# Routed experts of a four-stage fp32 block: no staging copies of the weights, and a second product in two precisions by token half

## What was changed

The middle steps are written out, so every matmul names its expert's slice of e1 and e2, and the copies into e1s and e2s are gone. The first token half (even k) keeps the second product in high and low parts, with eh and el now two deep each and in other buffers. The second half (odd k) has no such parts: hp goes into one plain fp32 product with the unsplit weights e2raw, with 64 result rows instead of 128. ScalarE and VectorE order their work anew, and wb is four deep instead of two. At the end each sum is copied once into acc as plain fp32, and one plain fp32 product with wuraw takes the place of three fp32r products.

```diff
-        wuh = place("C", "wuh", [P, D], FP32R)
-        wul = place("C", "wul", [P, D], FP32R)
...
-        e1s = [place("C", f"e1s{n}", [P, 2, HID], FP32R) for n in range(2)]
-        e2s = [place("C", f"e2s{n}", [P, 2, LAT], FP32R) for n in range(2)]
+        e2 = place("C", "e2", [P, NE, 2, LAT], FP32R)
...
-        wb = [place("D", f"wb{n}", [P, T], FP32) for n in range(2)]
+        wb = [place("D", f"wb{n}", [P, T], FP32) for n in range(NWB)]
+        acc = place("D", "acc", [P, T], FP32)
+        eh = [ph[n][:, :] for n in range(2)]
+        el = [pl[n][:, :] for n in range(2)]
         sq = [place("D", f"sq{n}", [P, HALF], FP32)[:, :] for n in range(4)]
         hp = [place("D", f"hp{n}", [P, HALF], FP32)[:, :] for n in range(4)]
-        eh = [place("D", f"eh{n}", [P, HALF], FP32R)[:, :] for n in range(4)]
-        el = [place("D", f"el{n}", [P, HALF], FP32R)[:, :] for n in range(4)]
...
-        def expert_halves(eng, step):
-            for k in range(4):
-                step(k, k // 2, k, True)
-            with eng.Fori(1, NE // 2 - 2) as i:
-                for u in range(4):
-                    step(4 * i + u, 2 * i + u // 2, u, False)
-            for k in range(2 * NE - 8, 2 * NE):
-                step(k, k // 2, k % 4, False)
-        def within(k):
-            return not isinstance(k, int) or k < 2 * NE
+        HALVES = 2 * NE
+        ROWS = (P, LAT)
...
-            def spread(e, n, first):
-                if not first:
-                    sp.wait_ge(S["scaled"], 2 * (e - 1))
-                sp.dma_start(wb[n][:, :], wrow[bass.ds(e, 1), :].broadcast_to((P, T))).then_inc(S[f"wb_in{n}"], 16)
-            spread(0, 0, True)
-            spread(1, 1, True)
-            with sp.Fori(1, NE // 2) as i:
-                spread(2 * i, 0, False)
-                spread(2 * i + 1, 1, False)
+            for e in range(NE):
+                if e >= NWB:
+                    sp.wait_ge(S["scaled"], 2 * (e - NWB + 1))
+                sp.dma_start(wb[e % NWB][:, :], wrow[e:e + 1, :].broadcast_to((P, T))).then_inc(S[f"wb_in{e % NWB}"], 16)
...
-            low(wul[:, :], wuraw[:, :], wuh[:, :], 6, "moe_low")
-            low(e2[:, :, 1, :], e2raw[:, :, :], e2[:, :, 0, :], 7, "moe_low")
+            low(e2[:, :, 1, :], e2raw[:, :, :], e2[:, :, 0, :], 6, "moe_low")
...
-            def scale(k, e, u, first):
-                if u % 2 == 0:
-                    pool.wait_ge(S[f"wb_in{u // 2}"], 8 * (e - u // 2) + 16)
+            for k in range(HALVES):
+                e, u = k // 2, k % 4
+                if k % 2 == 0:
+                    pool.wait_ge(S[f"wb_in{e % NWB}"], 16 * (e // NWB) + 16)
                 pool.wait_ge(S["drained"], drained(MOE0) + 2 * k + 1)
-                pool.tensor_tensor(hp[u], hp[u], half(wb[u // 2][:, :], u % 2), ALU.mult).then_inc(S["scaled"], 1)
-            expert_halves(pool, scale)
+                pool.tensor_tensor(hp[u], hp[u], half(wb[e % NWB][:, :], k % 2), ALU.mult).then_inc(S["scaled"], 1)
...
-            copy(wuh[:, :], wuraw[:, :], "moe_high")
...
-            def rectify(k, u, first):
+            def expert_high(k):
+                act.wait_ge(S["scaled"], k + 1)
+                if k >= 4:
+                    act.wait_ge(S["expert_sum"], k - 3)
+                copy(eh[k // 2 % 2], hp[k % 4], "expert_high")
+            for k in range(HALVES):
                 act.wait_ge(S["filled"], MOE0 + 2 * k + 1)
-                if not first:
+                if k >= 4:
                     act.wait_ge(S["drained"], drained(MOE0) + 2 * (k - 4) + 1)
-                act.activation(sq[u], gates_of[u % 2], ACT.Relu).then_inc(S["rectified"], 1)
-            def square(k, u):
+                act.activation(sq[k % 4], gates_of[k % 2], ACT.Relu).then_inc(S["rectified"], 1)
                 act.wait_ge(S["rectified"], k + 1)
-                act.activation(sq[u], sq[u], ACT.Square).then_inc(S["squared"], 1)
-            def expert_scalar(k, e, u, first):
-                v, fresh = (u + LEAD) % 4, first and u + LEAD < 4
-                if within(k + LEAD):
-                    rectify(k + LEAD, v, fresh)
-                act.wait_ge(S["scaled"], k + 1)
-                if not first:
-                    act.wait_ge(S["expert_low"], k - 3)
-                    act.wait_ge(S["expert_sum"], k - 3)
-                copy(eh[u], hp[u], "expert_high")
-                if within(k + LEAD):
-                    square(k + LEAD, v)
-            for k in range(LEAD):
-                rectify(k, k, True)
-                square(k, k)
-            expert_halves(act, expert_scalar)
+                act.activation(sq[k % 4], sq[k % 4], ACT.Square).then_inc(S["squared"], 1)
+                if k % 2 == 0 and k:
+                    expert_high(k - 2)
+            expert_high(HALVES - 2)
             for h in range(2):
-                act.wait_ge(S["expert_sum"], 2 * NE)
-                copy(half(ah, h), bank[4 + h], "acc_high")
+                act.wait_ge(S["expert_sum"], HALVES - 1 + h)
+                copy(half(acc[:, :], h)[0:ROWS[h], :], bank[4 + h][0:ROWS[h], :], "acc_ready")
...
-            def stage_in(e, n, first):
-                if not first:
-                    dve.wait_ge(S["filled"], MOE0 + 4 * (e - 1))
-                dve.tensor_copy(e1s[n][:, :, :], plain(e1[:, bass.ds(e, 1), :, :].rearrange("p o a b -> p (o a) b")))\
-                   .then_inc(S["stage_in"], 1)
-            def stage_out(e, n, first):
-                if not first:
-                    dve.wait_ge(S["expert_sum"], 2 * (e - 1))
-                dve.tensor_copy(e2s[n][:, :, :], plain(e2[:, bass.ds(e, 1), :, :].rearrange("p o a b -> p (o a) b")))\
-                   .then_inc(S["stage_out"], 1)
-            dve.wait_ge(S["e1_low"], 4)
-            dve.wait_ge(S["moe_low"], 7)
-            for n in range(2):
-                stage_in(n, n, True)
-                stage_out(n, n, True)
...
-            def hidden(k, u, first):
+            def expert_low(k):
+                dve.wait_ge(S["expert_high"], k // 2 + 1)
+                if k >= 4:
+                    dve.wait_ge(S["expert_sum"], k - 3)
+                sub(el[k // 2 % 2], hp[k % 4], eh[k // 2 % 2], "expert_low")
+            for k in range(HALVES):
+                u = k % 4
                 dve.wait_ge(S["squared"], 2 + k + 1)
                 dve.wait_ge(S["filled"], MOE0 + 2 * k + 2)
-                if not first:
-                    dve.wait_ge(S["expert_high"], k - 3)
-                    dve.wait_ge(S["expert_low"], k - 3)
+                if k >= 4:
+                    dve.wait_ge(S["expert_sum"], k - 3)
                 dve.tensor_tensor(hp[u], sq[u], ups[u], ALU.mult).then_inc(S["drained"], 2)
-            def expert_vector(k, e, u, first):
-                if u % 2 and within(k + 2) and not (first and u == 1):
-                    stage_out(e + 1, 1 - u // 2, False)
-                dve.wait_ge(S["expert_high"], k + 1)
-                if not first:
-                    dve.wait_ge(S["expert_sum"], k - 3)
-                sub(el[u], hp[u], eh[u], "expert_low")
-                if within(k + LEAD):
-                    hidden(k + LEAD, (u + LEAD) % 4, first and u + LEAD < 4)
-                if u % 2 == 0 and within(k + 6):
-                    stage_in(e + 3, 1 - u // 2, False)
-            for k in range(LEAD):
-                hidden(k, k, True)
-                if k == 1:
-                    stage_in(2, 0, False)
-            expert_halves(dve, expert_vector)
-            for h in range(2):
-                dve.wait_ge(S["acc_high"], h + 1)
-                sub(half(al, h), bank[4 + h], half(ah, h), "acc_low")
+                if k % 2 == 0 and k:
+                    expert_low(k - 2)
+            expert_low(HALVES - 2)
...
-            def gates_ups(k, e, u, first):
-                if u % 2 == 0:
-                    pe.wait_ge(S["stage_in"], e + 1)
+            def gates_ups(k):
+                e, u = k // 2, k % 4
                 for m in range(2):
-                    if m == 0 and not (first and u < 2):
+                    if m == 0 and k >= 2:
                         pe.wait_ge(S["rectified"], k - 1)
                     elif m:
-                        pe.wait_ge(S["drained"], drained(MOE0) - 1 + (0 if first else 2 * (k - 3)))
+                        pe.wait_ge(S["drained"], drained(MOE0) - 1 + (2 * (k - 3) if k >= 4 else 0))
                     o = ups[u] if m else gates_of[u % 2]
-                    pe.matmul(o, e1s[u // 2][:, m, :], half(xlh[:, :], u % 2), start=True, stop=False)
-                    pe.matmul(o, e1s[u // 2][:, m, :], half(xll[:, :], u % 2), start=False, stop=True).then_inc(S["filled"], 1)
+                    pe.matmul(o, e1[:, e, m, :], half(xlh[:, :], k % 2), start=True, stop=False)
+                    pe.matmul(o, e1[:, e, m, :], half(xll[:, :], k % 2), start=False, stop=True).then_inc(S["filled"], 1)
             def shared_out(q):
```

(68 more changed lines are left out.)

## The computation

```python
B, S, EMB = (4, 256, 256)
LAT, HID = (64, 128)
E, K = (16, 8)
SCALE = 2.5
...
b, s, d = x.shape
x2 = x.reshape(-1, d)
shared = x2 @ sw1.T * _sqrelu(x2 @ swg.T) @ sw2.T
xl = x2 @ Wdown.T
probas = jax.nn.sigmoid(x2 @ Wg.T)
_, idx = jax.lax.top_k(probas + biases, K)
p = jnp.take_along_axis(probas, idx, axis=-1)
p = p / p.sum(-1, keepdims=True) * SCALE
T = x2.shape[0]
w_dense = jnp.zeros((T, E), x2.dtype).at[jnp.arange(T)[:, None], idx].add(p)
acc = jnp.zeros_like(xl)
for e in range(E):
    ye = xl @ rw1[e].T * _sqrelu(xl @ rwg[e].T) @ rw2[e].T
    acc = acc + w_dense[:, e:e + 1] * ye
out = shared + acc @ Wup.T
return out.reshape(b, s, d)
```

## Where the time went without the edit

| | |
|---|---|
| median of 3 runs | 554.65 us (552.8 to 557.39) |
| the profiled execution | 553.94 us, span of its trace 552.1 us |
| busy: TensorE, VectorE, ScalarE, GpSimd | 401.3, 432.4, 337.4, 209.2 us |
| mean granted TensorE clock | 0.833 |
| routed experts, first to last GpSimd multiply | 474.09 to 539.90 us of the span |

### Profiler output for the unedited kernel

One profiled execution on the slowest core, in us unless ns is written; L12 is line 12 of the kernel. 1 busy time (PEld: TensorE's weight loads), 2 busy tenths in 40 slices (PEclk: granted clock), 3 DMA queues, 4 the chain that ended last, 5 costly groups with the idle time before them and its releaser, 6 DMA issues.

```text
span 552.1 us, 9499 instructions
## 1 busy us (share of the span) xinstructions
PE 401.3 (73%) x2738; PEld 294.0 (53%) x2764; DVE 432.4 (78%) x633; ACT 337.4 (61%) x558; POOL 209.2 (38%) x313
## 2 busy tenths in 40 slices
PE   1789997979997626666777767767765569766774
PEld 1567786867886612444444444444443567544554
DVE  5777646588535759989999999999997675899995
ACT  4444325422232448887889888888889442877671
POOL 2656623052200347333433333333333600566671
PEclk9999999989999766775557776777777587999999
DMA  8620000000000766787888888888889100433322
GB/s 309 247 77 1 1 2 0 1 0 1 2 0 1 192 105 110 137 146 150 155 156 158 156 157 156 156 155 152 152 152 153 38 2 4 153 116 114 121 107 76
DMA packets 146551, 56.16 MB, mean 102 GB/s; under 512 B 134992, under 2 KB 143056, under 8 KB 145888
## 3 DMA queue, kind: packets, MB, share of 16 engines
q1 hardware_dynamic: 146528, 55.87, 45.7%
HBM read 21.19 MB, written 1.11 MB: 40 GB/s over the span
## 4 chain that ended last, share of the span: by engine, by line
PE 34%; DVE 23%; issue 14%; ACT 14%; DMA 9%; POOL 3%; SPq 1%; DVEq 1%; ACTq 1%; POOLq 0%
DMA pT<-pu 7%; ACT pu L753 7%; DVE smax L1075 6%; PE psum L1231 6%; PE psum L1232 5%; PE psum L1233 5%; PE psum L1279 4%; PE psum L1408 4%; PE psum L1371 3%; PE psum L1251 3%; DVE pl L850 2%; DVE el L850 2%; ACT sq L821 2%; DVE prod L893 2%; DMA toki<-in_tok 2%
## 5 line engine op out<-in xcount | busy, mean ns | idle before, releaser
L753 ACT ACTIVATE pu<-psum,smax,qsh 128x1024 uint16<-128x1024 f32 x128 | 154.1, 1212 | 20.1 <-POOL smax L360 15.2
L1075 DVE TENSOR_REDUCE smax<-psum 128x1 f32<-128x1024 f32 x128 | 153.3, 1215 | 7.9 <-PE psum L1408 7.3
L1408 PE MATMUL psum<-kT,qT 128*128 128x512 bf16 x230 | 103.9, 539 | 64.0 <-ACT pu L753 49.6
L360 POOL TENSOR_SCALAR smax<-smax,nqsh 128x1 f32<-128x1 f32 x120 | 45.5, 379 | 131.1 <-DVE smax L1075 131.1
L1393 PEld LDWEIGHTS psum<-vint,pT 128*128 128x128 bf16 x1024 | 56.8, 107 | 65.6 <-issue 38.4
L621 POOL TENSOR_TENSOR hp<-hp,wb 128x512 f32<-128x512 f32 x32 | 46.8, 1482 | 55.8 <-DMA wb<-router_rows 36.8
L1049 DVE CAST pT<-pT 128x2048 bf16<-128x2048 uint16 x64 | 48.7, 761 | 22.4 <-DMA pT<-pu 21.9
L1393 PE MATMUL psum<-vint,pT 128*128 (+1 forms) x1024 | 55.6, 176 | 9.9 <-DVE pT L1049 9.7
L1408 PEld LDWEIGHTS psum<-kT,qT 128*128 128x128 bf16 x256 | 18.7, 112 | 69.4 <-ACT pu L753 54.2
L893 DVE TENSOR_TENSOR prod<-gate_s,psum 128x512 f32<-128x512 f32 x34 | 23.3, 685 | 40.5 <-POOL gate_s L498 17.1
L672 ACT ACTIVATE gate_s<-psum 128x512 f32<-128x512 f32 x34 | 20.2, 595 | 25.0 <-PE psum L1233 25.0
(11 more groups left out here) (213 smaller groups left out, 1022.0 us busy)
## 6 DMA issues: line engine op xcount, KB each, us to landing
wb<-router_rows SPq DMA_DIRECT2D x16, 512.0 KB, 3.6
cps<-in_cpw SPq DMA_DIRECT2D x3, 1024.0 KB, 12.3
X<-in_x SPq DMA_DIRECT2D x2, 512.0 KB, 3.9
craw<-in_ctx_t SPq DMA_DIRECT2D x1, 1024.0 KB, 7.8
tab<-in_table SPq DMA_DIRECT2D x1, 1024.0 KB, 10.3
side<-in_upper SPq DMA_DIRECT2D x1, 1024.0 KB, 14.3
e1raw<-in_rwg_t SPq DMA_DIRECT2D x2, 512.0 KB, 10.1
e1raw<-in_rw_t SPq DMA_DIRECT2D x2, 512.0 KB, 10.4
```

The source lines that it names most:

```text
L360: eng.tensor_scalar(smax[t % 4][:, 1:2], smax[t % 4][:, 0:1], nqsh[n][:, t:t + 1], LOG255, ALU.mult, ALU.add).then_inc(S["maxed"], 1)
L753: act.activation(part(pu, n, t), scores[slot(n, t)], ACT.Exp, bias=smax[t % 4][:, 1:2], scale=qsh[n % 3][:, t:t + 1], accum_out=zsum[n % 3 ...
L1075: dve.reduce_max(smax[t % 4][:, 0:1], scores[slot(n, t)], AX.X).then_inc(S["reduced"], 1)
L1408: mm = pe.matmul(scores[slot(n, t)][:, b * HALF:(b + 1) * HALF], qT[n % 3][:, t * P:(t + 1) * P], kT[n % 3][:, b * HALF:(b + 1) * HALF], s ...
```

## On the chip

The edit saved 2.4% of the run time.

The changed kernel takes 541.36 us (median of 4 runs, 540.04 to 542.28) against 554.5 us before: ratio 0.9758, 95% interval 0.9726 to 0.9789, so 13.1 us or 2.4 per cent less. The profiled execution spans 538.2 us (552.1 before).

The account below looks back on a forecast made before the run. The prediction took GpSimd's 3.4 us, close to TensorE's 3.24, plus waits to bound a round at 3.5 us; multiplies ending 11.2 us sooner and a tail 3 us shorter take 14 us off 554.65, giving 540.5 us, range 535 to 548.

Parts of the forecast that it names:

- The round: 3.5 us forecast: Routed experts: one expert's two token halves would take 3.5 us instead of 4.34, with four engines near their limits.
- TensorE at 3.24 us: Routed experts: ten fp32r products at 0.23 us and one plain fp32 product at 0.94 sum to 3.24 a round.
- the price of the plain fp32 product: TensorE in the experts: a plain fp32 product of 512 columns was taken to cost about 0.94 us.
- GpSimd's sum: Routed experts: two multiplies of 1.42 us, with one subtraction of 0.6 fitted between them, make 3.4 a round.
- a margin for waits: Routed experts: waits between four engines near their limits were expected to bring the round to 3.5 us.
- TensorE's clock could be left out: Routed experts: the granted clock is 1.00 and TensorE gets denser, so no clock effect was counted.
- The tail: 3 us forecast: After GpSimd's last multiply: 1.0, 0.6, 3.8, 0.7 and 2.8 make 8.9 us instead of 12.2, 3 us less.
- the forecast 54.6: GpSimd's expert multiplies: first four take 5.57 us, the other 28 come at 1.75 each, the last ending at 528.7.
- the first multiply: Start of the experts: GpSimd's multiplies would start at 474.09 as before, since the routing weights arrive no earlier.
- The side it might have ended on: Experts: plain fp32 in TensorE's fixed order and shared SBUF hold a round at 4.8 us, 558.5 in all; slower 0.03.

Follow-up runs that it names:

- e1s: Not a run: a buffer of the kernel before, into which VectorE copied expert weights from e1 for TensorE to read; the change drops these copies.
- e2s: Not a run: a buffer of the kernel before, into which VectorE copied expert weights for TensorE to read; the change drops these copies.

## Afterwards

### Why the prediction was right, and which of its steps missed

**The cause of the gain.** The time fell by 13.1 us because the change takes work off VectorE, which had set the pace of the experts. Before, VectorE was busy all the time there (10.00 of 10 us) and a round of one expert took 4.34 us; the changed kernel takes 3.51. From start to start, four operations at 0.6 us and two copies at 0.7 and 1.2 us fill the old round. The copies were dear beside GpSimd's multiply, as VectorE's timeline of the kernel before shows, ahead of the experts with GpSimd idle and in the loop:

```profile
454.98 0.22 DVE L1135 CAST e2s<-e 128x128 fp32r<-128x128 f32 x1
...
481.93 0.79 DVE L1128 CAST e1s<-e 128x256 fp32r<-128x256 f32 x1
482.64 1.30 DVE L1135 CAST e2s<-e 128x128 fp32r<-128x128 f32 x1
483.86 0.68 DVE L850 TENSOR_TENSOR el<-hp,eh 128x512 fp32r<-128x512 f32 x1
```

The prediction named this cause rightly: both copies and one subtraction go. The change needed only one of the two for most of its gain. With the copies gone and both token halves still split in high and low parts, and all else as in the changed kernel (but for four eh and el buffers and sums of 128 rows for both halves), it took 537.44 us, 16.8 below before. With the copies put back and the second half left unsplit it took 542.26 us, 12.0 below. The old kernel with nothing but the later copies left out had a round of 3.46 us in the traced execution (543.9 us), so the copies do hold the old round by themselves, though two of its four executions took 552 us, for a reason that stays open.

**What each part of the change is worth.** All four kernels but the first have the new order of work, four wb buffers and the plain up-projection at the end:

| | both halves split | second half plain fp32 |
|---|---|---|
| copies on VectorE | 554.3 us (kernel before) | 542.26 us |
| no copies | 537.44 us | 541.36 us (the change) |

The two gains don't add: each takes work off VectorE, and with one of them in place another engine is the next limit. Once the copies are gone, the plain fp32 product costs about 3 us (2.9 by the ratios to before, 3.9 by the medians, 2.6 by 16 rounds of 3.51 instead of 3.35), since it moves the limit to TensorE; the whole change is that much slower than it would be with both halves left split. While the copies stay, the plain product is worth 12.0 us together with the new order and the tail. One subtraction less on VectorE gives most of that by the round (3.74 us instead of 4.34, 9.6 us over 16). No run has the new order and the written-out steps without one of the two parts, so what they give by themselves isn't shown.

**The round: 3.5 us forecast, 3.51 measured, for another reason.** The prediction summed TensorE at 3.24 us, took GpSimd at 3.4 for the limit and added waits. In truth TensorE's own sum, 3.50 us without a wait, is the round. (That it is busy for 10.00 of 10 us wouldn't show this: with both halves split it was at 9.78, with products for 2.8 us in a round of 3.35.) The step that missed is the price of the plain fp32 product: 1.00 us where 0.94 was taken, and the product behind it takes 0.43 instead of 0.23, because its weights load only once the plain one is over. Together 1.20 us, 0.26 more in each round. GpSimd's sum was too big the other way. One subtraction lengthens its round by 0.42 us, not by the 0.6 taken (in kernels where it never pauses, its round took 3.35 us beside two subtractions and 2.93 beside one); and the two multiplies are 2.5 us without it, not 2.84, as the pair of 2.83 us that gave 1.42 each held a lengthened multiply already (the shortest there took 1.27). So GpSimd would have allowed 2.93 us, as the next run shows. That the round still came out at the forecast 3.5 us is luck: GpSimd's sum, 0.5 us too long, with a margin for waits that didn't come, met TensorE's true sum. With the plain product swapped for two fp32r ones on the first half's data (the second half's sum left out), the kernel took 533.3 us, 7 to 8 us less, with GpSimd's rounds at 2.93 us, which shows that TensorE was the limit. That TensorE's clock could be left out was right: it is granted at 1.00 in the experts before and after. The Trainium skill (FP8 and Floating Point Precision, TensorE Precision Notes) says that true FP32 takes four passes through the array; the trace fits it, with 1.00 us against 0.23 for an fp32r product of the same 512 columns, a little over four times.

**The tail: 3 us forecast, 0.5 measured.** The prediction let the last second product end 1.0 us after GpSimd's last multiply. With TensorE the limit, it runs late instead: GpSimd ends at 526.46 and TensorE's last expert product at 530.30, 3.8 us later, as the shared expert's products and the first half's stand in line before it. From there to the end it is 7.9 us, as forecast for a copy, the plain products of the up-projection, the last addition and the store; before, it was 8.55 from the end of the last expert product, and 3.65 from GpSimd's end to there. So what the tail gained is 0.65 us after the last product, where the high and low split of the sums is dropped, and it lost 0.2 ahead of it.

**Why the total came out so close.** The forecast was 540.5 us, the time 541.36. The multiplies took 53.7 us instead of the forecast 54.6, the stretch behind them 11.7 instead of 8.9, and the first multiply came 1.35 us early in the traced run, which the change doesn't explain. Errors of 2.8 us one way were partly made up, by luck, by 0.9 and 1.35 the other way.

**The side it might have ended on.** That TensorE's fixed order and shared SBUF hold a round at 4.8 us didn't happen: the order costs no gap, as TensorE shows none. Four wb buffers instead of two did nothing either: with two the kernel took 540.36 us at the same ratio.

### What to carry to other kernels

Sum every engine's round in order of its start-to-start times, not only the engine that is relieved: the gain of taking work off the busy one ends at the next sum, and here that was an engine to which the same change had added 0.7 us a round (1.20 us in place of two products of 0.23). Try the parts of a change by themselves; two that relieved the same engine didn't add here, and one of them cost time beside the other. And where one engine becomes the limit, count its arrears in the tail, not the last operation alone.

### What the runs showed of the hardware

- A plain fp32 product of 512 columns holds TensorE for 1.00 us, and the next fp32r product then takes 0.43 instead of 0.23. The trace of the changed kernel shows what goes with it: between fp32r products the weights of the next one load while one runs, but behind the plain one their load begins at the end. ScalarE's relu, to which the row at 492.50 puts the wait down, had ended at 492.01, and the row at 527.17, behind another plain product, waited for nothing that the profile shows (TensorE's timeline of weight loads, then that of its products):

```profile
492.50 0.19 PEld L1430 LDWEIGHTS psum<-xlh,e 128*128 128x128 f32 x1 [0.81 <-ACT sq L798]
492.61 0.19 PEld L1431 LDWEIGHTS psum<-xll,e 128*128 128x128 f32 x1
...
527.17 0.19 PEld L1165 LDWEIGHTS psum<-s2h,hh 128*128 128x128 f32 x1 [0.81 <-issue]
```

```profile
491.50 1.07 PE L1458 MATMUL psum<-hp,e2raw 128*64 128x512 f32 x2
492.50 0.50 PE L1430 MATMUL psum<-xlh,e 128*128 128x512 f32 x1
```

- Where VectorE reads two operands from SBUF while GpSimd multiplies, both get longer: with both halves split the subtraction took 1.16 us (0.69 alone) and the multiply 1.74 (1.30, the median in the changed kernel, where most run with little overlap). VectorE's product with one operand in PSUM stayed at 0.67 to 0.69 us in every run. The Trainium skill (GPSIMD Engine Reference, Specifications) has the two engines share SBUF interfaces, with contention for VectorE instructions that have two SBUF inputs or run in a 2-port mode; the traces agree as to the subtraction, with two SBUF inputs, and to the product, with one. The copies, which also have one, grew nonetheless, from 0.22 us alone to as much as 1.30 beside GpSimd; whether they ran in a 2-port mode no trace shows.
- Halving the result rows didn't shorten a product: fp32r products with 64 result rows, in the kernel with the lighter TensorE work, came 0.23 us apart, like those with 128.
